# Attention probabilities turned through DRAM and VectorE instead of TensorE, and half an output projection moved

**Profile.** How to read it: one execution, slowest core, us unless ns; L and a number is a source line. 1 busy time by engine, 2 the same in 40 slices (tenths; PEclk the granted TensorE clock), 3 DMA queues, 4 the chain that set the end, 5 groups by cost and what they waited for, 6 DMA issues and landing times.

```text
span 733.5 us, 9514 instructions
## 1 busy us (share of the span) xinstructions
PE 686.8 (94%) x2428; PEld 393.0 (54%) x2429; DVE 340.8 (46%) x831; ACT 199.6 (27%) x562; POOL 175.3 (24%) x226
## 2 busy tenths in 40 slices
PE   6999899989999899999999999996898999999992
PEld 3555344435678777777776565543333444444440
DVE  4898333441013756567575577463123333333321
ACT  4443332324224433324332242221011111111110
POOL 2244210100000000040422405263024332233332
PEclk9999999999999999999999999999999999999997
DMA  9999995021000000010113102037776767866643
GB/s 338 412 420 420 422 422 218 0 107 66 1 1 0 1 1 1 1 58 1 57 46 100 57 1 116 0 130 195 246 234 101 190 103 179 235 118 109 102 57 43
DMA packets 47569, 97.39 MB, mean 133 GB/s; under 512 B 5760, under 2 KB 27008, under 8 KB 45856
## 3 DMA queue, kind: packets, MB, share of 16 engines
q1 hardware_dynamic: 17072, 66.13, 24.0%
q0 software_dynamic: 8816, 18.00, 12.7%
q10 hardware_dynamic: 21648, 12.85, 6.0%
HBM read 42.93 MB, written 54.17 MB: 132 GB/s over the span
## 4 chain that ended last, share of the span: by engine, by line
PE 36%; DMA 4%; issue 3%; DVE 3%; ACT 1%; SPq 1%; POOL 1%; another core or an unknown queue 1%; ACTq 0%; POOLq 0%; DVEq 0%
PE ps L1094 28%; PE ps L1249 4%; DMA out<-rq,sidx 2%; PE ps L1085 2%; DMA kv<-in_experts 1%; PE ps L1237 1%; DVE r L959 1%; PE ps L1221 1%; ACT r L675 1%; SPq L389 1%; POOL slot_rows L530 0%; DVE smx L941 0%; DVE r L957 0%; ACTq L389 0%
## 5 line engine op out<-in xcount | busy, mean ns | idle before, releaser
L1094 PE MATMUL ps<-kv,rq 128*128 x432 | 196.1, 602 | 5.9 <-SPq L459 3.0
L1094 PEld LDWEIGHTS ps<-kv,rq 128*128 128x128 f32 x432 | 79.8, 193 | 95.8 <-issue 95.3
L1094 PE MATMUL ps<-zT,r 128*128 128x256 f32 (+1 forms) x400 | 92.9, 388 | 1.5 <-ACT kv L637 0.9
L1249 PE MATMUL ps<-r 128*128 128x512 f32 x192 | 85.1, 593 | 0.0
L560 POOL DMA_INDIRECT out<-rq,sidx x36 | 56.7, 1574 | 115.8 <-DMA out<-rq,sidx 94.6
L1094 PEld LDWEIGHTS ps<-zT,r 128*128 128x128 f32 x400 | 75.0, 190 | 15.6 <-issue 5.0
L675 ACT ACTIVATE r<-ps,snm 128x128 f32<-128x128 f32 x128 | 45.3, 366 | 105.7 <-DVE snm L943 105.7
L530 POOL DMA_INDIRECT slot_rows<-zrow,sloti x32 | 32.5, 1016 | 115.5 <-DVE sloti L1005 107.9
L491 POOL TENSOR_SCALAR ve<-mv 128x1 f32<-128x1 f32 x32 | 7.3, 228 | 220.6 <-DVE mv L856 220.5
L1249 PEld LDWEIGHTS ps<-r 128*128 128x128 f32 x192 | 35.2, 190 | 38.3 <-issue 38.3
L1033 DVE TENSOR_TENSOR rq<-ps,rq 128x256 f32<-128x256 f32 x36 | 15.2, 423 | 82.9 <-ACT rq L730 79.8
(11 more groups left out here) (163 smaller groups left out, 892.3 us busy)
## 6 DMA issues: line engine op xcount, KB each, us to landing
slot_rows<-rq SPq DMA_DIRECT2D x4, 8192.0 KB, 49.7
kv<-in_experts SPq DMA_DIRECT2D x9, 1536.0 KB, 7.5
rq<-slot_rows ACTq DMA_DIRECT2D x136, 64.0 KB
r<-in_Wq SPq DMA_DIRECT2D x1, 3072.0 KB, 21.4
r<-in_Wo SPq DMA_DIRECT2D x1, 3072.0 KB, 10.4
r<-in_ctx SPq DMA_DIRECT2D x8, 256.0 KB, 8.5
xr<-in_x SPq DMA_DIRECT2D x8, 256.0 KB, 8.4
r<-in_shared SPq DMA_DIRECT2D x1, 1536.0 KB
```

What stands on the lines that cost most here:

```text
L1094: mm = pe.matmul(out, lhs(k), rhs(k), start=(k == 0), stop=(k == n - 1))
L1249: mm = pe.matmul(ps[:, 7, :], oT[:, j % 2, m, :], wo[:, m, :], start=(m == 0), stop=(m == NQT - 1))
```

**Old kernel.**

| | before |
|---|---|
| median of 3 runs | 733.59 us (731.38 to 734.27) |
| the profiled execution | 735.28 us, its span 733.5 us |
| PE busy | 686.8 us (94%) |
| DVE busy | 340.8 us (46%) |
| ACT busy | 199.6 us (27%) |
| POOL busy | 175.3 us (24%) |
| granted TensorE clock, mean | 0.987 |
| DMA | 97.39 MB, mean 133 GB/s |

**Reference program.**

```python
x = x + _L0_xattn_ref(_layernorm(x), ctx, ctx)
x = x + _L0_ffn_ref(_layernorm(x), ...)
x = x + _L1_xattn_ref(_layernorm(x), ctx, Wq, Wk, Wv, Wo)
x = x + _L1_ffn_ref(_layernorm(x), gate_w, bias, ...)      # 16 experts, top 4, and a shared one

def _L1_xattn_ref(latents, context, Wq, Wk, Wv, Wo):
    hidden = jnp.concatenate([context, latents], axis=1)
    q = (latents @ Wq.T).reshape(b, q_len, H, HD)           # H, KV, HD = 16, 4, 96
    k = (hidden @ Wk.T).reshape(b, s_len, KV, HD)
    v = (hidden @ Wv.T).reshape(b, s_len, KV, HD)
    ...
    scores = jnp.einsum('bkgqd,bksd->bkgqs', q, k) * scale
    attn = jax.nn.softmax(scores, axis=-1)
    out = jnp.einsum('bkgqs,bksd->bkgqd', attn, v)
    ...
    return out @ Wo.T
```

**Change tried.**

`pn` leaves the scaled probabilities of a unit in SBUF. Instead of the four transposes and the copy, SyncE stores the block (128 x 512 float32, 256 KB) to one of two DRAM buffers, waits for the store and for the turn of the unit before, and loads it back with four DMAs of 64 KB, so that the 32-wide quadrants change places, into one buffer `pquad`. VectorE then turns all 32 x 32 blocks with one `transpose`, in the place that `t` has in the list. ScalarE writes the exponentials in an order of columns that lets the loads take runs of 512 bytes. The load of the shared expert's weights (1.5 MB, on the same queue) stands between the probabilities' transfers of units 22 and 23. In the list, `pv` of the last unit moves behind `ln_t` and `op0` of the last tokens.

```diff
+    prob_d = nc.dram_tensor("probabilities", (2, P, D), F32, kind="Internal").ap()
+    pquad_d = prob_d.rearrange("n (a j) (b e) -> n b j a e", a=4, b=4)
...
-        prob = r1[:, 6144:7168].rearrange("p (n u s) -> p n u s", n=2, u=4)
+        prob = r1[:, 6144:7168].rearrange("p (n b u i) -> p n b u i", n=2, b=4, u=4)
...
+        pquad = sb("pquad", [P, D])
...
-        prog += [("sh_gu", 3), ("pv", NU - 1), ("ln_t", 3, J - 2), ("op0", J - 1), ("gate", J - 2), ("gate_v", J - 2)]
+        prog += [("sh_gu", 3), ("ln_t", 3, J - 2), ("op0", J - 1), ("pv", NU - 1), ("gate", J - 2), ("gate_v", J - 2)]
...
# SyncE
-            sp.wait_ge(s_q, 4 * G)
-            sp.dma_start(wsh, ws_d).then_inc(s_ws, 16)
+
+            for n in range(NU):
+                sp.wait_ge(s_pn, n + 1)
+                sp.dma_start(prob_d[n % 2], prob[:, n % 2, :, :, :].rearrange("p b u i -> p (b u i)")).then_inc(s_pst[n % 2], 16)
+                if n:
+                    sp.wait_ge(s_ptv, n)
+                sp.wait_ge(s_pst[n % 2], 16 * (n // 2 + 1))
+                for b in range(4):
+                    sp.dma_start(pquad[b * QD:(b + 1) * QD, :].rearrange("p (a e) -> p a e", a=4),
+                                 pquad_d[n % 2, b, :, :, :]).then_inc(s_pld, 16)
+                if n == 22:
+                    sp.wait_ge(s_q, 4 * G)
+                    sp.dma_start(wsh, ws_d).then_inc(s_ws, 16)
...
# ScalarE
                     if n >= 2:
-                        act.wait_ge(s_tr, TRN[("t", n - 2)] + 1)
+                        act.wait_ge(s_pst[n % 2], 16 * (n // 2))
                     for u in range(4):
-                        e = act.activation(prob[:, n % 2, u, :], ps[:, 2 + n % 2, u * P:(u + 1) * P], ACT.Exp,
+                        e = act.activation(prob[:, n % 2, :, u, :],
+                                           ps[:, 2 + n % 2, u * P:(u + 1) * P].rearrange("p (b i) -> p b i", b=4), ACT.Exp,
...
-                elif kind == "t":
-                    n = step[1]
-                    if n >= 2:
-                        act.wait_ge(s_o, n - 1)
-                    copied(step, probT[:, n % 2, :])
...
# VectorE
+                elif kind == "t":
+                    n = step[1]
+                    dve.wait_ge(s_pld, 64 * (n + 1))
+                    if n >= 2:
+                        dve.wait_ge(s_o, n - 1)
+                    dve.transpose(probT[:, n % 2, :].rearrange("p (u a j) -> p a u j", u=4, a=4),
+                                  pquad[:, :].rearrange("p (a u i) -> p a u i", a=4, u=4)).then_inc(s_ptv, 1)
...
# TensorE
-                elif kind == "t":
-                    n = step[1]
-                    pe.wait_ge(s_pn, n + 1)
-                    transposes(tbank(step), prob[:, n % 2, :, :].rearrange("p u s -> p (u s)"), 4).then_inc(s_tr, 1)
                 elif kind == "pv":
...
-                    pe.wait_ge(s_trc, TRN[("t", n)] + 1)
+                    pe.wait_ge(s_ptv, n + 1)
```

More of the change, by code:

```diff
@@ L211, in build @@
         s_pn = sem("probs_done")
+        s_pst = [sem(f"probs_stored{i}") for i in range(2)]
+        s_pld = sem("probs_loaded")
+        s_ptv = sem("probs_transposed")
         s_o = sem("pv_done")
@@ L373, in order @@
             return {step: i for i, step in enumerate(p for p in prog if p[0] in kinds)}
-        TRN = order(("a_t", "ln_t", "t", "gate", "place", "count"))
+        TRN = order(("a_t", "ln_t", "gate", "place", "count"))
         KVN = order(("kv",))
@@ L784, in probs @@
                 link(dve.reciprocal(srs[:, n % 4, :], ssum[:, n % 4, :]))
-                dve.tensor_tensor(prob[:, n % 2, :, :], prob[:, n % 2, :, :],
-                                  srs[:, n % 4, :].rearrange("p (u a) -> p u a", a=1).to_broadcast((P, 4, P)),
+                dve.tensor_tensor(prob[:, n % 2, :, :, :], prob[:, n % 2, :, :, :],
+                                  srs[:, n % 4, :].rearrange("p (b u i) -> p b u i", b=1, i=1).to_broadcast((P, 4, 4, QD)),
                                   ALU.mult).then_inc(s_pn, 1)
```

**Effect.** New time over old: 1.0145, so slower.

The changed kernel takes 742.66 us (median of 4 runs, 741.53 to 746.72), the kernel before beside it 732.63 us: ratio 1.0145, 95% interval 1.012 to 1.0169. It is slower by 1.45%.

What follows compares the result with a forecast made beforehand. The prediction took the chain through the DRAM round trip and VectorE's turn and copies, from one unit to the next but one, to bound the attention stage: 733.6 + 12 (units) + 6 (end) = 752 us, between 724 and 782.

Steps and rivals of the forecast that it cites:

- TensorE's saving would turn into waiting: In the attention units: four transposes fewer, 0.60 us per unit, 19 us at most, would become TensorE waiting time.
- The round trip of 8 us: Per attention unit: store 4.1 us, issuing four loads 2.0 us, about 2 us until the last lands, one after another.
- the prediction's own sum: Attention chain over two units: trip 8, turn 0.7, maximum through copies 4.8, other VectorE work 1.6; 15.1 / 2 = 7.6 us per unit.
- its rival: Attention units: trip under 6 us stays behind TensorE's projections, gains 15 to 19 us, about 720 us; faster had 0.19.
- 12 us more in the units: Attention units: 7.6 us each against 7.2 before, 31 x 0.4 = 12 us more.
- 6 us more at the end: After the last unit: last turn and the copy for the moved half output projection stand exposed, about 6 us.

**Why the prediction was right about the direction, and wrong about the cause.**

**The forecast and the result.** The prediction said 752 us, 18 us more, between 724 and 782; measured were 742.66 us, 10 us more. The time lies in the range and the sign is right, but the step is 1.45%. With 2% as the least that counts as slower it is "same", to which the prediction gave 0.06, against 0.75 for slower. The path by which it reached its time was another than the one measured.

**The main cause.** The change puts a 0.7 us operation per unit, the turn of the 32 x 32 blocks, into VectorE's queue, and over the 32 units that queue had waited for TensorE for only about 15 us, its slack. TensorE then stands and waits for VectorE: 17.9 us in seven places, against 3.9 us before. With nothing but this operation added to the kernel before, writing to a spare buffer, with no DMA and with TensorE's transposes kept, the kernel took 744.79 us, ratio 1.0137 (1.0102 to 1.0172); the change took 742.66 us, ratio 1.0145 (1.012 to 1.0169). With the operation taken off VectorE in the changed kernel (ScalarE copied the landed block instead) and the DRAM trip left in, the ratio was 1.0002 (0.9971 to 1.0033).

**How it could have been read beforehand.** The attention's stretch of the kernel before:

```profile
225.00:452.00 227.00, 222.63 (x1060) 160.92 (x1061) 144.97 (x448) 80.72 (x320) 43.59 (x51) 1.00 0.09 33
```

In these 227 us VectorE was busy for 145.0 us, waited 40.9 us for ScalarE's exponentials, which stand inside a unit between VectorE's own maximum and its own scaling, and 17.0 us in front of four layer norms, where GpSimd had eight indirect DMAs to issue before it computed the norm's factor (the factor's last operation ends at 331.94 us in the kernel after, VectorE goes on at 332.04). Together that is 202.9 us, or 6.4 us of each 7.19 us unit, and none of it is a wait for TensorE. With 0.7 us more it is 7.1 us, nearly as long as the unit had been; the waits for TensorE and for a landing that were left after the change (6.1 and 2.4 us, 0.3 us per unit) make it 7.4. Measured: 7.53 us per unit. A queue that is 46% busy by the page of the profile was nearly full in this stage. Of TensorE's 17.9 us, 9.7 stand right behind the four layer norms, so the order of GpSimd's list has a part in the loss; no run changed that order. The Trainium skill, "PSUM — Partial Sum Buffer", Engine vs sequencer instructions, says that VectorE's queue is strictly first in, first out; this case's timelines agree: in the kernel after, scores that are done at 240.6 us have their maximum only at 244.6 us, behind the turn (242.34 us) and the copies that stand ahead of it in the list.

**That TensorE's saving would turn into waiting** was right. The saving itself was set too high, at 0.60 us per unit and 19 us at most, by a row of the trace that holds the four transposes of a unit:

```profile
444.32 0.60 PE L1085 MATMUL ps<-cst,r 128*128 128x128 f32 x4
...
444.76 1.03 PE L1237 MATMUL ps<-r,kv 128*96 128x256 f32 x4
```

The next matmuls start 0.44 us after the transposes do, so it is an estimated 32 x 0.44 = 14 us. TensorE was busy only 6.6 us less over the kernel. The rest is about what the lower clock cost: by the mean granted clocks, 0.976 over 741.0 us and 0.987 over 733.5 us, 17.8 us of full clock were lost after and 9.5 us before, an estimated 8.2 us more.

**The round trip of 8 us** was the step that failed: the prediction let the trip through DRAM set the pace, in a chain in which the probabilities of one unit lead, through store, loads, turn, copies and the next maximum, to those of the unit after the next. The trip takes 5.6 us: the 256 KB store landed in 2.0 us, where the prediction borrowed 4.1 us from a 128 KB load issued at the busy start of the kernel, and the four loads took 1.7 us to issue and 1.8 us more to land. With 5.6 in place of 8 the prediction's own sum gives (5.6 + 0.7 + 4.8 + 1.6) / 2 = 6.35 us per unit, less than the 7.2 of before, and it would have forecast a faster kernel. It named that case as its rival, a trip under 6 us and a kernel of about 720 us; the condition came true and the time did not, so the rival failed as well. Neither added up VectorE's queue by itself, with the waits in it. With the trip removed and the turn kept, the kernel took 741.55 us, ratio 1.0076 (1.0044 to 1.0108): by the ratios the trip is worth about 5 us. VectorE was seen waiting 5.1 us for the loads, but that the two are the same is not shown, as in the profiled execution without the trip the units were no closer together (233.2 us against 233.3 us). The Trainium skill, "DMA: Bandwidth & Descriptors", Anatomy of one DMA — SWDGE (gpsimd) path, puts the fixed part of a transfer issued by GpSimd at about 2.0 us and the rest at 436 GB/s. Carried over to the 256 KB store, which SyncE issued, that would be an estimated 2.6 us; the trace has 2.0 us, and that decides.

**12 us more in the units** came out at 10.3 us, from 7.19 to 7.53 us per unit, through another mechanism. That the two figures are close is luck: a trip that was put too long made up for a queue that was not added up.

**6 us more at the end** did not come. VectorE waited 2.7 us for the last block and TensorE 1.9 us behind it, but from the last maximum to the end it was 280.6 us, against 284.5 us before. Why it was shorter stays open. In the kernel before with only VectorE's extra operation it was 743.0 - 461.6 = 281.4 us, but in the kernel before with the context's copies moved to ScalarE, where TensorE and not VectorE holds the stage, it was 727.1 - 446.5 = 280.6 us too, so a stage that VectorE holds does not explain it. With the half output projection put back in its old place in the changed kernel the ratio was 1.0139 (1.0083 to 1.0195), so, as forecast, moving it hid little.

**Where TensorE's 14 us went.** With the turn on VectorE and its other work unchanged they are nearly worthless: the kernel before with VectorE's turn beside TensorE's transposes took 744.79 us, the changed kernel with neither transposes nor DRAM trip 741.55 us. With VectorE relieved, most of them still do not come through. In the changed kernel with the five copies of the context on ScalarE (726.83 us, ratio 0.987) VectorE waited 13.2 us for landings in 10 units; the kernel before with the same move took 729.82 us, ratio 0.9914, and the two intervals overlap. What the change would bring with both the turn and the trip out of the way was not tried, so how the remaining loss splits between the trip and the clock stays open.

**The clock.** The granted clock between 227 and 449 us fell from 1.00 to 0.96: at least 16.3 us of it in four stretches at the lower of its two levels (1.2 instead of 2.4 GHz), each soon after TensorE had waited for VectorE (4.15, 2.64, 2.74 and 2.72 us). The first of them:

```profile
244.80:251.50 6.70, 6.70 (x21) 5.59 (x22) 4.41 (x12) 2.01 (x11) 0.00 (x0) 0.53 0.21 67
```

The rows speak for a consequence rather than the cause: with VectorE's operation alone added to the kernel before, the clock was 0.98 there, and the units took the same time, 233.7 us. What it adds to the loss was not measured by itself.

**What to carry to other kernels.**

Before work is moved off the busiest engine, add up each other engine's queue per iteration, with its waits for engines other than the one that is relieved, and compare that with the period: here VectorE stood at 6.4 of 7.19 us while its busy share read 46%. Where such a wait has no releaser in the profile, look in the timeline for what ended just before: here it was GpSimd, held by its own DMA issues. The round trip of 5.6 us, three quarters of a unit, cost about 0.7%, while the 0.7 us instruction that consumes it cost 1.37% by itself on a queue that was nearly full. The cheapest test of such a move is to add only the new instruction to the old kernel: that gave a ratio of 1.0137, against 1.0145 for the whole change. And relief on the right queue was the better change: moving five copies of 1.5 us per unit from VectorE to ScalarE took 0.9% off the kernel before (5.7 us) and 2.75% off the changed one.

**What the runs showed of the hardware beyond expectation.**

A 256 KB store to DRAM landed in 2.0 us (median of 32), half of the 4.1 us of a 128 KB load issued at the start of the kernel. The DMA share was 0.29 around the stores and 0.91 from 2 to 4 us, while that load was under way; that the traffic made the difference, and not load against store, is likely but not shown. Still, a transfer's time is better taken from a stretch with like traffic. VectorE's transpose of a 128 x 512 float32 tile in 32 x 32 blocks took 0.70 to 0.71 us, like its other operations of this width.
